# Attention prologue: tokens loaded, normed, turned and projected by batch inside the block of the rounds

## What was changed

The load block and the norm function go. Tokens are loaded by batch, each with its own semaphore, batch 0 first; `bv`, `bo` and `wo` get a later semaphore. Statistics, power and normalising go by batch. Before round 0 only batch 0 is turned, and ScalarE takes one of the four masked copies of the position keys; the other three come behind the bias copies. Batches 1, 2 and 3 are turned in rounds 4, 6 and 8 into bank 5 and copied there. Round 0 waits for the first of the two bias copies alone.

```diff
--- before.py
+++ after.py
@@ -814,40 +814,6 @@
     nc.gpsimd.tensor_copy(down[:, 1, 0:1], ident[:, P - 1:P]).then_inc(made, 1)
-def layer_norm_tiles(nc, src, dst, name):
...
 def relative_attention(nc, x_in, x1, attn, w, scratch, kept, rope):
@@ -887,23 +853,11 @@
             x = pT[:, 0, :, :].rearrange("p a (t d) -> p (a t) d", d=D)
             table, wpT, wp = pT[:, 1, 0, :], pT[:, 1, 1, 0:D], pT[:, 1, 2, 0:D]
             xnT = sb2("xnT_a", [P, TILES * P])
-            LOADS = 8 * 16
-            loaded, x_loaded = sem("loaded"), sem("x_loaded")
-            with nc.Block() as block:
-                @block.sync
-                def _(sp):
-                    sp.dma_start(x, x_in).then_inc(x_loaded, 16)
-                    for dst, src in ((ident[:, :], w["ident"]), (wpT, w["wpT"][:, :, 0, :].rearrange("h p d -> (h p) d")),
-                                     (table, w["fcols"][:, 1, 0:S]), (wproj[:, :, :], w["wproj"][:, 0:3, :]),
-                                     (kept["wo"][:, :], w["wproj"][:, 3, :]), (cols[:, :], w["cols"]),
-                                     (bv[:, :], w["rows"][:, 0, :]), (kept["bo"][:, :], w["rows"][:, 1, :])):
-                        sp.dma_start(dst, src).then_inc(loaded, 16)
-                    sp.wait_ge(x_loaded, 16)
-            layer_norm_tiles(nc, x, attn, "norm1")
+            LOADS, LATER = 5 * 16, 3 * 16
+            loaded, later_loaded = sem("loaded"), sem("later_loaded")
+            x_loaded = [sem(f"x_loaded{b}") for b in range(BATCH)]
+            norm_stats, norm_meanvar, norm_rstd = sb2("norm1_stats", [P, TILES, 6]), sb2("norm1_meanvar", [P, TILES, 2]), sb2("norm1_rstd", [P, TILES])
+            norm_consts = sb2("norm1_consts", [P, 2, STEPS])
             UNITS = BATCH * VARS
             ROUNDS = UNITS * STEPS * 2
@@ -920,7 +874,7 @@
             oT = sb2("oT_a", [P, S])
             inv = sb2("inv", [P, 2, STEPS, 2])
             ps = second.enter_context(nc.psum_tensor("ps_b", [P, 8, 512], F32))
-            names = ("turned copied mask_made biases wp_turned wp_copied pos_made pos_read q_made k_made v_made q_read "
+            names = ("n_stats n_var n_consts n_eps n_rstd normed turned copied mask_made biases wp_turned wp_copied pos_made pos_read q_made k_made v_made q_read "
                      "k_read v_read cleared filled zeroed blank w_made w_copied c_made c_taken scaled p_turned p_ready o_summed o_copied o_turned inv_made "
                      "o_done").split()
             s = {n: sem(n) for n in names}
@@ -950,6 +904,7 @@
+            TURNS = {4: 1, 6: 2, 8: 3}
             PROJECTIONS = {0: ("k", 0), 2: ("v", 0)}
             for b in range(1, BATCH):
                 PROJECTIONS.update({32 * b - 20: ("q", b), 32 * b - 14: ("k", b), 32 * b - 8: ("v", b)})
@@ -958,7 +913,22 @@
             with nc.Block() as block:
                 @block.sync
                 def _(sp):
+                    def load_x(b):
+                        tiles = slice(b * STEPS, (b + 1) * STEPS)
+                        sp.dma_start(x[:, tiles, :], x_in[:, tiles, :]).then_inc(x_loaded[b], 16)
+                    load_x(0)
+                    for dst, src in ((wpT, w["wpT"][:, :, 0, :].rearrange("h p d -> (h p) d")), (ident[:, :], w["ident"]),
+                                     (table, w["fcols"][:, 1, 0:S]), (cols[:, :], w["cols"]),
+                                     (wproj[:, :, :], w["wproj"][:, 0:3, :])):
+                        sp.dma_start(dst, src).then_inc(loaded, 16)
+                    for b in range(1, BATCH):
+                        load_x(b)
+                    for dst, src in ((bv[:, :], w["rows"][:, 0, :]), (kept["bo"][:, :], w["rows"][:, 1, :]),
+                                     (kept["wo"][:, :], w["wproj"][:, 3, :])):
+                        sp.dma_start(dst, src).then_inc(later_loaded, 16)
                     sp.dma_start(kept["rope"][:, :, :, :], rope).then_inc(kept["rope_loaded"], 16)
                     def write(n):
                         u, i, g = of(2 * n)
@@ -1014,17 +984,18 @@
                             nc.tensor.matmul(ps[:, bank, :], wproj[:, "qk".index(kind), :], xnT[:, b * S:(b + 1) * S],
                                              start=True, stop=True).then_inc(s[kind + "_made"], 1)
+                    def turn_batch(b, bank):
+                        pe.wait_ge(s["normed"], STEPS * (b + 1))
+                        for t in range(STEPS):
+                            last = nc.tensor.transpose(ps[:, bank, t * P:(t + 1) * P], attn[:, b * STEPS + t, :], ident[:, :])
+                        last.then_inc(s["turned"], 1)
                     pe.wait_ge(loaded, LOADS)
                     nc.tensor.transpose(ps[:, 4, 0:D], wpT, ident[:, :]).then_inc(s["wp_turned"], 1)
-                    for t in range(TILES):
-                        nc.tensor.transpose(ps[:, t // 4, (t % 4) * P:(t % 4 + 1) * P], attn[:, t, :],
-                                            ident[:, :]).then_inc(s["turned"], 1)
                     pe.wait_ge(s["wp_copied"], 1)
                     nc.tensor.matmul(ps[:, 5, :], wp, table, start=True, stop=True).then_inc(s["pos_made"], 1)
-                    pe.wait_ge(s["copied"], BATCH)
+                    turn_batch(0, 0)
                     project("q", 0, 6)
-                    pe.wait_ge(s["pos_read"], VARS)
-                    pe.wait_ge(s["q_read"], 2)
                     turned_units, in_bank_7 = 0, None
                     def positions(at, a, b):
@@ -1037,8 +1008,11 @@
                         c = r - LAG
                         if r < ROUNDS and r % (ROUNDS // BATCH) == 0:
-                            pe.wait_ge(s["q_read"], 2 * (r // (ROUNDS // BATCH) + 1))
+                            pe.wait_ge(s["q_read"], 2 * (r // (ROUNDS // BATCH)) + 1)
+                        if r < ROUNDS // BATCH and r % (2 * STEPS) == 0:
+                            pe.wait_ge(s["pos_read"], r // (2 * STEPS) + 1)
                         if 0 <= c < ROUNDS and c % (ROUNDS // BATCH) == 0:
+                            pe.wait_ge(s["q_read"], 2 * (c // (ROUNDS // BATCH) + 1))
                             pe.wait_ge(s["k_read"], VARS * (c // (ROUNDS // BATCH) + 1))
                             pe.wait_ge(s["v_read"], STEPS * (c // (ROUNDS // BATCH) + 1))
                         if r < ROUNDS:
@@ -1059,7 +1033,13 @@
                                     pe.wait_ge(s[in_bank_7[0]], in_bank_7[1])
                                 in_bank_7 = (READERS[kind][0], READERS[kind][1] * (b + 1))
                             project(kind, b, 7 if r > 0 else 4)
+                        if r in TURNS:
+                            pe.wait_ge(s["pos_read"], VARS)
+                            at_least(pe, s["copied"], TURNS[r] if TURNS[r] > 1 else 0)
+                            turn_batch(TURNS[r], 5)
                         t = c - 1
+                        if t == 0:
+                            pe.wait_ge(s["copied"], BATCH)
                         if 0 <= t < ROUNDS:
                             for k in range(2):
                                 pe.wait_ge(s["scaled"], 2 * t + k + 1)
@@ -1095,20 +1075,35 @@
                 @block.vector
                 def _(dve):
-                    for n in range(NW):
-                        nc.vector.memset(wrows_of[n][:, :, :, 0:1], 0.0).then_inc(s["zeroed"], 1)
+                    def statistics(b):
+                        dve.wait_ge(x_loaded[b], 16)
+                        for t in range(b * STEPS, (b + 1) * STEPS):
+                            nc.vector.bn_stats(norm_stats[:, t, :], x[:, t, :]).then_inc(s["n_stats"], 1)
+                        dve.wait_ge(s["n_stats"], STEPS * (b + 1))
+                        for t in range(b * STEPS, (b + 1) * STEPS):
+                            nc.vector.bn_aggr(norm_meanvar[:, t, :], norm_stats[:, t, :]).then_inc(s["n_var"], 1)
+                    def normalise(b):
+                        dve.wait_ge(s["n_rstd"], b + 1)
+                        for t in range(b * STEPS, (b + 1) * STEPS):
+                            nc.vector.tensor_scalar(attn[:, t, :], x[:, t, :], norm_meanvar[:, t, 0:1], norm_rstd[:, t:t + 1],
+                                                    ALU.subtract, ALU.mult).then_inc(s["normed"], 1)
+                    statistics(0)
                     dve.wait_ge(loaded, LOADS)
                     nc.vector.tensor_reduce(extra[:, 0:VARS], ident[:, :].rearrange("p (g a d) -> p a g d", a=VARS, d=DP), AX.XY,
                                             ALU.add).then_inc(s["mask_made"], 1)
                     nc.vector.tensor_tensor(extra[:, 8:9], cols[:, 0:1], cols[:, 2:3], ALU.add).then_inc(s["biases"], 1)
                     nc.vector.tensor_tensor(extra[:, 9:10], cols[:, 0:1], cols[:, 3:4], ALU.add).then_inc(s["biases"], 1)
+                    dve.wait_ge(s["wp_turned"], 1)
+                    nc.vector.tensor_copy(wp, ps[:, 4, 0:D]).then_inc(s["wp_copied"], 1)
```

(53 more changed lines are left out.)

## What the kernel has to compute

```python
x = x + attention(layernorm(x))            # x: (4, 512, 128) f32, 16 heads of 8
#   q, k, v = heads(xn @ W + b)
#   pos = heads(sinusoid(512, 128) @ Wp + bp)
#   score = ((q + u) @ k.T + relative_shift((q + v) @ pos.T)) / sqrt(8)
#   out = softmax(score) @ v @ Wo + bo
x = x + local_ffn_layers(layernorm(x))     # six local-attention and feed-forward layers
```

## The kernel as it stood

| what | before |
|---|---|
| median of 3 runs | 2142.66 us (2138.87 to 2146.07) |
| span of the profiled execution | 2143.9 us |
| PE / DVE / ACT / POOL busy | 94% / 70% / 60% / 71% |
| statistics of 16 tiles (VectorE) | 7.59 to 10.78 us |
| normalising of 16 tiles (VectorE) | 15.29 us, 4.19 us |
| turning of 16 tiles (TensorE) | 20.25 us, 3.17 us |
| copy of one turned batch (ScalarE) | 0.59 us |
| projection of q, batch 0 (TensorE) | 24.15 us, 1.13 us |
| ScalarE's first bias copy (qvT), second (quT) | 27.05 us, 0.70 us; 27.62 us, 0.71 us |
| ScalarE's first scratch copy | 29.66 us |
| DMA share, GB/s, 36 to 50 us | 1.00, 275 |
| DMA share, GB/s, 400 to 440 us | 1.01, 339 |
| DMA share, GB/s, 440 to 480 us | 0.22, 74 |

### Its profile

The page is one execution under the profiler, slowest core; times in us unless marked ns, Lnnn a source line. Parts: engine busy times, 40 slices in busy tenths (PEclk is TensorE's granted clock), DMA queues, the critical chain, the costliest instruction groups (busy, mean ns, idle before and its releaser), DMA issues.

```text
span 2143.9 us, 84229 instructions
## 1 busy us (share of the span) xinstructions
PE 2022.6 (94%) x35763; PEld 1356.1 (63%) x35763; DVE 1497.0 (70%) x2268; ACT 1286.6 (60%) x1844; POOL 1522.5 (71%) x2307
## 2 busy tenths in 40 slices
PE   4789999878999999999999999999999999999997
PEld 1455555545666667666766667666676666766675
DVE  2445454458877887777877787777877788778773
ACT  3567777634656665665656565566656666566653
POOL 3344444458878887788877778778887788777880
PEclk8899999998999999999999999999999999999998
DMA  4999999932323222242222422224222242222221
GB/s 125 289 347 355 344 357 344 348 126 61 74 62 111 68 65 65 63 113 67 72 62 62 113 62 69 65 62 120 63 66 62 63 117 70 62 62 63 68 72 43
DMA packets 120004, 261.51 MB, mean 122 GB/s; under 512 B 29092, under 2 KB 34128, under 8 KB 118864
## 3 DMA queue, kind: packets, MB, share of 16 engines
q1 hardware_dynamic: 119632, 256.13, 41.4%
HBM read 87.06 MB, written 68.29 MB: 72 GB/s over the span
## 4 chain that ended last, share of the span: by engine, by line
PE 68%; POOL 4%; DVE 3%; issue 2%; ACT 1%; POOLq 0%; DVEq 0%; ACTq 0%
PE ring L463 22%; PE ring L529 9%; PE ring L473 8%; PE yps L541 7%; PE ring L499 7%; PE ring L569 5%; PE ring L510 4%; PE tpose L579 3%; PE ring L491 1%; POOL roped L275 1%; DVE turned L643 1%; PE tpose L551 1%; DVE ss L652 1%; DVE stats L701 0%; POOL ss L248 0%
## 5 line engine op out<-in xcount | busy, mean ns | idle before, releaser
L643 DVE TENSOR_TENSOR turned<-ring,ropes 128x1024 f32<-128x1024 f32 x384 | 452.0, 1219 | 303.0 <-PE ring L463 303.0
L240 POOL TENSOR_TENSOR roped<-turned 128x512 f32<-128x512 f32 x384 | 522.5, 1386 | 170.4 <-PE ring L473 169.0
L463 PE MATMUL ring<-wqkv,xT 128*128 128x512 f32 x1152 | 567.4, 616 | 5.2 <-ACT xT L328 4.0
L275 POOL TENSOR_TENSOR roped<-roped,rnorm 128x1024 f32<-128x1024 f32 x192 | 361.5, 1904 | 7.5
L1170 POOL TENSOR_SCALAR less<-less,lowest 128x512 f32<-128x512 f32 x256 | 175.3, 697 | 240.0 <-DVE lowest L1139 240.0
L1139 DVE CUSTOM_DVE_ANT_0 less<-ps_b,shifted 128x512 f32<-128x512 f32 x256 | 166.6, 688 | 226.0 <-PE ps_b L1002 79.7
L463 PEld LDWEIGHTS ring<-wqkv,xT 128*128 128x128 f32 x1152 | 198.2, 192 | 161.0 <-issue 149.8
L369 ACT COPY pT<-ring 128x1024 f32<-128x1024 f32 x96 | 97.2, 1012 | 305.8 <-PE ring L510 305.8
L529 PEld LDWEIGHTS ring<-pT,vwin 64*64 64x64 f32 x12288 | 198.5, 134 | 51.9 <-issue 51.5
L317 ACT ACTIVATE squares<-ring 128x1024 f32<-128x1024 f32 x192 | 197.3, 1028 | 55.8 <-DVE turned L643 55.8
L529 PE MATMUL ring<-pT,vwin 64*64 64x32 f32 x12288 | 219.7, 220 | 4.9 <-issue 3.4
(11 more groups left out here) (133 smaller groups left out, 3234.7 us busy)
## 6 DMA issues: line engine op xcount, KB each, us to landing
vwin<-v SPq DMA_DIRECT2D x1536, 64.0 KB, 2.0
shifted<-scratch_w SPq DMA_DIRECT2D x64, 1024.0 KB, 12.6
scratch_w<-wrows SPq DMA_DIRECT2D x48, 1026.0 KB, 10.9
scratch_w<-x SPq DMA_DIRECT2D x16, 1026.0 KB, 10.4
wqkv<-in_l_wqkv SPq DMA_DIRECT2D x6, 1536.0 KB, 6.9
wo<-in_l_wo SPq DMA_DIRECT2D x6, 512.0 KB
w<-in_l_w SPq DMA_DIRECT2D x6, 342.0 KB
w<-in_l_w SPq DMA_DIRECT2D x6, 171.0 KB
```

The lines of the kernel that those rows point to most:

```text
L240: nc.gpsimd.tensor_tensor(halves[2][:, :, side, :], halves[0][:, :, side, :], halves[1][:, :, 1 - side, :], ALU.add).then_inc(s[name + "_a ...
L275: nc.gpsimd.tensor_tensor(whole, whole, norm, ALU.mult).then_inc(s[name + "_roped"], 1)
L463: last = nc.tensor.matmul(out[:, half, :], xT[:, t % SEQT * P:(t % SEQT + 1) * P], wqkv[:, layer_of(t), at + half * 512:at + (half + 1) * ...
L643: ins = nc.vector.tensor_tensor(turned[:, n, part, :].rearrange("p (h d) -> p h d", d=DH), heads, table, ALU.mult)
```

## Expected

Scratch-array traffic filling the DMA engines was taken as the bound. Round 0 starting 14.6 us earlier, less 1.6 and 1.0 us given back, made 12.0 us less: 2130.5 us, range 2124 to 2138.

## On the chip

Change in run time: -0.46%.

The kernel after took 2135.02 us (median of 6 runs, 2129.15 to 2137.92) against 2144.66 us before (median of 6 runs, 2138.87 to 2148.68): 9.6 us less, a ratio of 0.9954 with a 95% interval of 0.9937 to 0.9970, so 6.4 to 13.5 us. The forecast was 2130.5 us, between 2124 and 2138.

The account below looks back on a forecast made before the run.

Parts of the forecast that it names:

- The end moves with the first write: Attention stage: its end and the local layers move whole with the first scratch write, issued at 35.47 us before.
- The loads that the first work needs: Prologue: the last load needed, wproj, is issued at 4.75 us and lands 3.2 us later, about 8.0 us.
- One batch passes from there to round 0 in 5.9 us: Prologue after the loads: one batch alone takes 5.9 us, so round 0 starts near 13.9 us instead of 28.47.
- 1.6 us are given back by the position copies: Between round 0 and ScalarE's first scratch copy: three position copies (2.1 us) and second bias copy (0.7) cost 1.6 us.
- 1 us is given back by the turning in rounds 4, 6 and 8: Rounds 4, 6, 8: three ScalarE copies of 0.6 us and some waits, counted as 1 us because DMA is already full.
- The other side: Rounds 4, 6, 8 wait for their batches, about 6.4 us each, leaving write gaps; time about 2150 us; slower given 0.04.

## Looking back

### Why the prediction was right, and which terms were mis-sized

The main cause of the measured 9.6 us (6.4 to 13.5) is that the first write to the scratch array goes out 12.2 us earlier, at 23.24 us instead of 35.47. From that write on the DMA engines are full with the scratch traffic (share 1.02 and 348 GB/s from 100 to 200 us after the change, 1.03 and 353 before), and the local layers behind it take the same time (1684.8 and 1685.3 us). With everything early except that write, held back to 35.44 us, the ratio to the kernel before was 1.0011 (0.9988 to 1.0035). So it is shown that the position of the write carries the gain. That the traffic is what bounds the stage behind it rests on its share alone: no run changed the traffic, and TensorE is 91% busy from 100 to 200 us. For the traffic speak two traces of one kernel (the change with the position copies first), taken on two chips: DMA share 1.03 and 1.02, but 351 and 327 GB/s and 421.5 and 450.1 us for the stage, with TensorE's busy share at 91% and 87%.

The kernels line up by their first write, each traced once or twice, the kernel before on one chip only. The third column is the shift of that write taken over the time before on the same chip:

| kernel | first write, us | shift alone would give | ratio measured |
|---|---|---|---|
| before | 35.47 | 1 | 1 |
| before, its three blocks merged into one, nothing by batch | 37.88 | 1.0011 | 1.0013 (0.9991 to 1.0034) |
| after, write held back | 35.44 | 1.0000 | 1.0011 (0.9988 to 1.0035) |
| after, all batches normed and turned ahead of round 0 | 27.32 | 0.9962 | 0.9974 (0.9952 to 0.9997) |
| after, the three late position copies ahead of the bias copies | 23.67 | 0.9945 | 0.9939 (0.9918 to 0.9960) |
| after | 23.24 | 0.9943 | 0.9954 (0.9937 to 0.9970) |

- *The end moves with the first write, because the DMA engines are full behind it and empty ahead of it.* Right, as above; every interval in the table holds its third column.
- *The loads that the first work needs are there at 8.0 us.* Too late: 6.5 us. The tokens' first batch is a quarter as long; the issue right behind it took 0.49 us of the queue instead of 2.06, and the weights were issued at 3.17 us where it was 4.75.
- *One batch passes from there to round 0 in 5.9 us.* Too short: 8.5 us (6.54 to 15.04). This is the step that failed. The sum left out two pieces that the new order puts into the path: the position matmul, which now stands ahead of the turning in TensorE's order and ran from 7.40 to 9.48 us, and behind it on ScalarE, which waited for it, a table load of 1.28 us at 9.59 us. A third was too small: the projection of q took 2.07 us where it took 1.13. With the small gaps around them these are 2.2, 1.3 and 1.0 us. On the other side the normalising and turning of one batch, 1.85 us in the sum, lay beside them: the tiles were turned by 10.33 us, and ScalarE was free for their copy at 11.56. Round 0 came at 15.04 us, 13.4 us earlier than before and not 14.6. With the blocks merged and nothing by batch, ScalarE's first work was the copy of the turned tiles, and the table load ran at 0.72 us, in idle time.
- *1.6 us are given back by the position copies between the bias copies and the first scratch copy.* Not on the path. With the three copies put back ahead of the bias copies the first write still came 8.2 us after round 0, in two traces, and the ratio was 0.9939 (0.9918 to 0.9960). TensorE's own order and its lower speed hold that write: round 0, the projection of k and rounds 1 and 2 ran one behind the other from 15.04 to 21.14 us, and the scratch copies of rounds 1 and 2 follow that from 21.16 us. With all batches turned ahead of round 0, that round and the projection of k took 1.13 and 1.12 us instead of 2.08 each, and the write followed round 0 by 5.8 us. There the term did count: the first scratch copy, at 23.92 us, came straight behind the position copies, while round 0 was done by 22.7.
- *1 us is given back by the turning in rounds 4, 6 and 8.* The first write is out before round 4's turning, at 24.32 us, so it can't touch it. Behind it TensorE did wait, 2.62 us for the normalised tiles of the last batch, but the first writes already filled the DMA engines (share 1.02 from 28 to 33 us). From round 0 to the first write it is 8.2 us, against 7.0 us before, so 1.2 us were given back where 2.6 were counted, and 0.95 of them are round 0 itself at the lower speed: the matmul behind it starts 2.01 us after it, and 1.06 us before.
- *The other side: the chain of batches 1 to 3 in the rounds eats the gain.* It did not. The DMA engines stayed full through those rounds (share 1.03 from 28.4 to 36 us, 0.97 from 36 to 50 us), and with these batches turned ahead of round 0 the first write came at 27.32 us, 4.1 us later than with the chain in the rounds.

The mechanism was right, but that the sum came out so close was luck, as its errors nearly cancel: 1.5 us of loads and 1.4 us of give-back on one side, 2.6 us of chain on the other, so 12.0 us were forecast and 12.2 us came at the first write. Both lie inside the interval of the measured gain, 6.4 to 13.5 us around 9.6. The forecast of 2130.5 us stood on a time before of 2142.66 us, which with three more runs became 2144.66, so 2.0 of the 4.5 us between forecast and result come from there. The single profiled pair, 16.5 us apart, overstates the gain, because the traffic's own pace changes from one execution to the next.

### What to carry to other kernels

Where full traffic follows an idle stretch, look for the first transfer and price a change of the prologue by how far it moves that one issue: a shift of engine work that leaves it in place was worth nothing that could be measured here. Feed the first unit of work alone through load, norm, turn and projection, and put the rest behind it. When the order of a prologue changes, add up its new path from the order of the instructions on each engine: pieces that the old trace did not charge there, here a matmul and a table load, can now lie on it. Removing barriers alone can cost: with the blocks merged and nothing else changed, the normalising took 4.0 us longer, because the barrier had also kept GpSimd's table work away from VectorE, and the first write came 2.4 us later.

### What the runs showed of the hardware

- VectorE's normalising of a 128x128 f32 tile (one input and the output in SBUF) took 0.34 us alone. 16 of them, which overlap a little, took 4.19 us alone in the kernel before, 8.19 us beside GpSimd's memsets and selects with the blocks merged, and 4.19 us again once GpSimd waited for them there. The last batch of the kernel after shows it within the rounds, where GpSimd's memsets start at 30.29 us:

```profile
26.66 1.11 DVE L1089 TENSOR_SCALAR x<-pT_a,norm_meanvar,norm_rstd 128x128 f32<-128x128 f32 x4 [1.40 <-POOL norm_rstd L1174]
...
30.29 0.31 POOL L794 MEMSET down<- 128x256 f32 x1
30.37 2.11 DVE L1089 TENSOR_SCALAR x<-pT_a,norm_meanvar,norm_rstd 128x128 f32<-128x128 f32 x4 [1.40 <-POOL norm_rstd L1174]
```

  The Trainium skill, page "SBUF — State Buffer", section "Who interferes with whom", says that `tensor_scalar` can enter a mode that takes the port pair shared with GpSimd, and that the other instruction is then blocked until the first is done. The trace agrees that the two interfere: the slowest normalising of the kernel after took 1191 ns, the median 342.

- TensorE does the same work at two speeds, and the row of the granted clock does not always tell which. The pair of matmuls that projects q took 1.13 us before, behind 16 transposes and the position matmul, and 2.07 us after. The granted clock reads 1.00 in both stretches (23 to 25 us before, 12 to 15 us after). But in the kernel before, where it reads 0.50 (52 to 56 us), such a pair took 2.08 us as well, and in a kernel that differs from the one after only in the order of ScalarE's copies, round 0 took the same 2.08 us as after the change in a stretch in which the clock reads 0.52 (14 to 21 us). So it is the durations that tell the lower level here. The order of the work alone does not decide it: of two traces of that kernel, the projection of q took 1.13 us in one and 2.07 us in the other. The Trainium skill, page "TensorE: Matmul & The Clock Gate", Part 1, names two levels, 1.2 and 2.4 GHz; the ratio of 1.8 between the two durations agrees with them roughly.

- Full DMA engines don't mean a fixed rate: 327 to 351 GB/s from 100 to 400 us for one and the same kernel on two chips, at a share of 1.02 and 1.03. What sets it no run here shows.
